# Queries kept as high and low halves once, half of the blocks normalised by GpSimd, x loaded ahead, tail mixing on three engines

## The edit

- Queries: each row is summed and turned once. One tile `q_both` holds a head's high half in 64 partitions and its low half in the other 64; the keys are two tiles, `k_high` and `k_low`, each twice along the partitions. The sum for tile 0, first half, is VectorE's. In blocks 0 and 1 one mask product serves a whole bank.
- Blocks 4 to 7: after the exponential VectorE takes a reciprocal per score job (`inverse`), and GpSimd multiplies P by it before the turns; their `spread` and `scale` are gone. Blocks 0 to 3 keep both.
- Loads: x of tile 0 and `first` are each split over the two queues; `q` waits for its own rows of hT alone (`own_ready`).
- Tail: for tile 1 VectorE mixes experts 0 to 3, ScalarE scales 4 to 7, TensorE sums these with the bias product. The router's weights are normalised after the selection.
- New lists on all engines and named buffers (`SPOTS`) for early stages.

```diff
 NORMED_BY_POOL = {1}
-ROPE_BY_POOL = {1}
+KEYS_BY_POOL = {1}
+QUERIES_BY_POOL = {1}
+SUM_BY_DVE = {(0, 0)}
+DEFERRED = [0, 1, 2, 3]
+RANK = {j: n for n, j in enumerate(j for j in SEQUENCE if j in DEFERRED)}
 MIX_BY_POOL = {0}
+MIX_BY_DVE = 4
...
     "pe": [
+        ("warm", 0, 8), ("warm", 4, 2), ("warm", 7, 6), ("mod", 0), ("xT", 0), ("warm", 8, 3), ("q", 0, 0), ("kv", 0),
+        ("q", 0, 1), ("warm", 6, 8), ("qT", 0, 0), ("xT", 1), ("mod", 1), ("kT", 0), ("qT", 0, 1), ("kv", 1), ("q", 1, 0),
+        ("scores", 0, 0), ("gates",), ("q", 1, 1), ("scores", 0, 1), ("scores", 1, 0), ("kT", 1), ("turn", 0, 0),
+        ("scores", 2, 0), ("pv", 0, 0), ("qT", 1, 0), ("scores", 2, 1), ("turn", 1, 0), ("turn", 1, 1), ("scores", 3, 0),
+        ("pv", 1, 0), ("pv", 1, 1), ("turn", 2, 0), ("turn", 2, 1), ("scores", 3, 1), ("turn", 2, 2), ("qT", 1, 1),
...
+        ("pv", 7, 4), ("pv", 7, 5), ("pv", 7, 6), ("pv", 7, 7), ("bias", 0), ("wo", 1), ("warm", 1, 9), ("norm2T", 1),
+        ("router", 1), ("expert", 1), ("combT", 1), ("bias", 1)],
...
     "dve": [
+        ("stats", 0), ("silu",), ("normed", 0), ("mod", 0), ("stats", 1), ("q", 0, 0), ("q", 0, 1), ("q_sum", 0, 0),
+        ("kv", 0), ("qT", 0, 0), ("mod", 1), ("kT", 0), ("qT", 0, 1), ("scores", 0, 0), ("scores", 0, 1), ("values", 0),
+        ("scores", 1, 0), ("turn", 0, 0), ("recip", 0), ("kT", 1), ("scores", 2, 0), ("o", 0), ("scores", 2, 1),
+        ("turn", 1, 0), ("turn", 1, 1), ("scores", 3, 0), ("qT", 1, 0), ("turn", 2, 0), ("scores", 3, 1), ("recip", 1),
...
     "pool": [
+        ("stats", 0), ("stats", 1), ("normed", 1), ("q", 0, 1), ("kv", 1), ("q", 1, 0), ("q", 1, 1), ("scale",),
+        ("spread", 0), ("spread", 1), ("spread", 2), ("inverse", 4, 0), ("inverse", 4, 1), ("inverse", 4, 2),
+        ("inverse", 4, 3), ("values", 1), ("spread", 3), ("inverse", 5, 0), ("inverse", 5, 1), ("inverse", 5, 2),
+        ("stats2", 0), ("inverse", 5, 3), ("inverse", 6, 0), ("inverse", 6, 1), ("inverse", 6, 2), ("inverse", 6, 3),
+        ("inverse", 7, 0), ("inverse", 7, 1), ("inverse", 7, 2), ("inverse", 7, 3), ("mix", 0), ("stats2", 1)],
 }
...
-        q_rows = sb("q_rows", [T, 2, 2 * PAIRS, DH])
-        k_both = sb("k_both", [2 * DH, BLOCKS, T], f32r)
-        q_high = sb("q_high", [2 * DH, BLOCKS, COLS], f32r)
-        q_low = sb("q_low", [2 * DH, BLOCKS, COLS], f32r)
+        q_rows = sb("q_rows", [T, 2, PAIRS, DH])
+        k_high = sb("k_high", [2 * DH, BLOCKS, T], f32r)
+        k_low = sb("k_low", [2 * DH, BLOCKS, T], f32r)
+        q_both = sb("q_both", [2 * DH, BLOCKS, COLS], f32r)
...
-            sp.dma_start(x_sb[:, in_blocks(0), :], x[:, in_blocks(0), :]).then_inc(loaded["x0"], 16)
-            for h in range(2):
-                sp.dma_start(wq_sb[:, h * BANK:(h + 1) * BANK], wq[:, h * BANK:(h + 1) * BANK]).then_inc(loaded[f"wq{h}"], 16)
+            sp.dma_start(x_sb[:, 0:2, :], x[:, 0:2, :]).then_inc(loaded["x0"], 16)
+            sp.dma_start(first_sb[:, 0:FIRST_HALF], first[:, 0:FIRST_HALF]).then_inc(loaded["first"], 16)
+            sp.dma_start(wq_sb[:, 0:BANK], wq[:, 0:BANK]).then_inc(loaded["wq0"], 16)
+            sp.dma_start(rope_k[:, in_blocks(0)], table_k[:, in_blocks(0)]).then_inc(loaded["rope_k0"], 16)
+            sp.dma_start(wq_sb[:, BANK:2 * BANK], wq[:, BANK:2 * BANK]).then_inc(loaded["wq1"], 16)
             sp.dma_start(x_sb[:, in_blocks(1), :], x[:, in_blocks(1), :]).then_inc(loaded["x1"], 16)
...
-                    queries = slice(quad * T, (quad + 1) * T)
-                    for c0 in range(0, (j + 1) * T, BANK):
-                        c1 = min(c0 + BANK, (j + 1) * T)
-                        parts.append((base + c0, base + c1, q_high[:, j, queries], keys[:, c0:c1]))
-                    for c0 in range(0, (j + 1) * T, BANK):
-                        c1 = min(c0 + BANK, (j + 1) * T)
-                        parts.append((base + c0, base + c1, q_low[:, j, queries], keys[:, c0:c1]))
-                    parts.append((base + j * T, base + (j + 1) * T, ident_r[:], mask_r[:]))
-                banks = [part[0] // BANK for part in parts]
-                for n, (c0, c1, stationary, moving) in enumerate(parts):
-                    last = nc.tensor.matmul(to[:, c0:c1], stationary, moving, start=banks[n] not in banks[:n],
+                    queries = q_both[:, j, quad * T:(quad + 1) * T]
+                    for keys in (high, low):
+                        for c0 in range(0, (j + 1) * T, BANK):
+                            c1 = min(c0 + BANK, (j + 1) * T)
+                            parts.append(((base + c0) // BANK, to[:, base + c0:base + c1], queries, keys[:, c0:c1]))
...
-                    for i in range(PAIRS):
+                    for i in range(PAIRS // 2):
                         last = nc.tensor.transpose(to[:, i * T:(i + 1) * T],
                                                    q_rows[:, g, 2 * i:2 * i + 2].rearrange("p e d -> p (e d)"), ident_sb)
-                        if i % OWN_BLOCKS == OWN_BLOCKS - 1:
-                            last.then_inc(filled, 1)
+                    last.then_inc(filled, 1)
                 elif name == "turn":
                     _, j, kb = stage
                     to, filled = take(stage)
                     for quad in range(QUADS):
-                        if kb == 0:
+                        if kb == 0 and j not in DEFERRED:
+                            for m, (q0, _, _) in enumerate(score_jobs(j)):
+                                if quad == q0:
+                                    pe.wait_ge(probs_ready, inverses_until(j, m))
+                        elif kb == 0:
                             for m, (q0, _, _) in enumerate(score_jobs(j)):
                                 if quad == q0:
                                     wait_taken(pe, ("scores", j, m))
...
                     u = stage[1]
-                    wait_taken(pe, ("spread", SEQUENCE[(u + 1) * OWN_BLOCKS - 1]))
+                    blocks = SEQUENCE[u * OWN_BLOCKS:(u + 1) * OWN_BLOCKS]
+                    pe.wait_ge(o_taken, PLACE[blocks[-1]] + 1)
+                    for j in [j for j in blocks if j in DEFERRED][-1:]:
+                        wait_taken(pe, ("spread", j))
                     pe.wait_ge(wo_scaled, 1)
...
-                    nc.tensor.matmul(to[:, 0:DIM], combT[:], eb_g[:], start=True, stop=True).then_inc(filled, 1)
+                    last = nc.tensor.matmul(to[:, 0:DIM], combT[:], eb_g[:], start=True, stop=stage[1] in MIX_BY_POOL)
+                    if stage[1] not in MIX_BY_POOL:
+                        for n in range(EXPERTS - MIX_BY_DVE):
+                            pe.wait_ge(scaled, (EXPERTS - MIX_BY_DVE) * mixed(stage[1]) + n + 1)
+                            last = nc.tensor.matmul(to[:, 0:DIM], ident_sb, y_act[:, n, :], start=False, stop=n == EXPERTS - MIX_BY_DVE - 1)
+                    last.then_inc(filled, 1)
...
-            act.dma_start(first_sb[:], first).then_inc(loaded["first"], 16)
+            act.dma_start(x_sb[:, 2:4, :], x[:, 2:4, :]).then_inc(loaded["x0b"], 16)
+            act.dma_start(first_sb[:, FIRST_HALF:], first[:, FIRST_HALF:]).then_inc(loaded["firstb"], 16)
             act.dma_start(rope_q[:], table_q).then_inc(loaded["rope_q"], 16)
...
+                elif name == "mix":
+                    u = stage[1]
+                    act.wait_ge(comb_ready, u + 1)
+                    if mixed(u) >= 1:
+                        wait_full(act, ("bias", u - 1))
+                    for n, e in enumerate(range(MIX_BY_DVE, EXPERTS)):
+                        from_ = wait_full(act, ("expert", u), e // 4 + 1)
+                        nc.scalar.mul(y_act[:, n, :], from_[:, e * DIM:(e + 1) * DIM], comb[:, e:e + 1]).then_inc(scaled, 1)
...
-                    for b in range(2):
-                        dve.wait_ge(q_high_ready, 4 * u + 2 * g + b + 1)
-                        last = nc.vector.tensor_tensor(bank_heads(q_low, 2 * DH, u, g, b), bank_of(from_, 2 * DH, b),
-                                                       bank_heads(q_high, 2 * DH, u, g, b), ALU.subtract)
+                    for e in range(2):
+                        dve.wait_ge(q_high_ready, 4 * u + 2 * g + e + 1)
+                        last = nc.vector.tensor_tensor(heads_of(rows_of(1 - e), u, g, e), turned_heads(from_, rows_of(e)),
+                                                       heads_of(rows_of(e), u, g, e), ALU.subtract)
                     last.then_inc(free_of(stage), 1)
+                elif name == "q_sum":
+                    _, u, g = stage
+                    wait_taken(dve, ("q", u, g))
+                    if u >= 1:
+                        wait_full(dve, ("qT", u - 1, g))
+                    nc.vector.tensor_tensor(q_rows[:, g], q_cos[:, g], q_sin[:, g], ALU.add).then_inc(q_sum[u, g], 1)
...
+                    _, j, m = stage
+                    q0, q1, _ = score_jobs(j)[m]
+                    wait_taken(dve, ("scores", j, m))
```

(112 more changed lines are left out.)

168 lines of the change are left out of this document (69 added, 99 removed).

## The computation

```python
h = layernorm(x) * (1 + ca) + sa              # x: (2, 1024, 128); sa..gb = silu(c) @ wmod
q, (k, v) = h @ Wq, split(h @ Wkv)            # 16 heads of 64 share one k and v
q, k = rope(q) * 64 ** -0.5, rope(k)
attn = softmax(causal(q @ k.T))               # per head, 1024 x 1024
x = x + ga * ((attn @ v) @ Wo)
h = layernorm(x) * (1 + cb) + sb
comb = top2_of_softmax(h @ gate_w.T)          # (tokens, 8), zero outside the top 2
x = x + gb * sum_e((h @ expert_w[e].T + expert_b[e]) * comb[:, e])
```

## Baseline

| what | before |
|---|---|
| time, median of 3 (range) | 117.5 us (117.16 to 117.81) |
| profiled execution: time; span of its slowest core (core 4) | 117.19 us; 115.4 us |
| busy in the span: TensorE, VectorE, ScalarE, GpSimd | 99.4, 76.6, 64.8, 38.7 us |
| busy from 13 to 33 us, same order | 16.8, 11.0, 8.2, 14.0 us; granted clock 0.83 |
| busy from 50 to 70 us | 20.0, 17.4, 14.8, 1.8 us; granted clock 1.00 |
| busy from 70 to 90 us | 20.0, 18.1, 16.2, 1.2 us; granted clock 1.00 |
| busy from 99 to 116 us | 9.7, 8.0, 1.7, 1.0 us |
| chain that ended last | TensorE 61%, VectorE 12%, issue 9%, DMA 8%, ScalarE 6% |

### One profiled run, no edit

The page is one execution under the profiler, slowest core; times in us unless marked ns, Lnnn a source line. Parts: engine busy times, 40 slices in busy tenths (PEclk is TensorE's granted clock), DMA queues, the critical chain, the costliest instruction groups (busy, mean ns, idle before and its releaser), DMA issues.

```text
span 115.4 us, 1656 instructions; the slowest of 8 cores (110.3 to 115.4 us)
## 1 busy us (share of the span) xinstructions
PE 99.4 (86%) x533; PEld 75.1 (65%) x533; DVE 76.6 (66%) x180; ACT 64.8 (56%) x145; POOL 38.7 (34%) x41
## 2 busy tenths in 40 slices
PE   4967594978795999999999999999999999959640
PEld 4744274838694978588589988888768655547310
DVE  0064479267458696999588899989997604553492
ACT  2200402347588889978686689789877854300200
POOL 2012395717999999220000122000200195101000
PEclk9999768599999999999999999999999999999999
DMA  1999930000000000000000000000000000000000
GB/s 23 175 260 340 325 118 0 0 3 0 0 6 0 0 3 0 0 0 6 0 0 0 0 0 6 0 0 0 0 3 0 6 0 0 0 23 0 6 0 23
DMA packets 2185, 3.82 MB, mean 33 GB/s; under 512 B 248, under 2 KB 896, under 8 KB 2176
## 3 DMA queue, kind: packets, MB, share of 16 engines
q1 hardware_dynamic: 1744, 3.15, 8.7%
q10 hardware_dynamic: 432, 0.56, 2.4%
HBM read 3.58 MB, written 0.13 MB: 32 GB/s over the span
## 4 chain that ended last, share of the span: by engine, by line
PE 61%; DVE 12%; issue 9%; DMA 8%; ACT 6%; ACTq 1%; POOLq 1%; POOL 0%; DVEq 0%
PE X L406 15%; PE X L504 13%; DMA const_sb<-const_dram 8%; PE O L423 6%; PE O L421 5%; PE O L418 5%; PE X L483 4%; PE X L467 2%; DVE q_low L815 2%; PE X L512 2%; DVE max_neg L719 2%; ACT P L584 2%; PE X L491 2%; DVE P_low L830 2%; PE X L521 2%
## 5 line engine op out<-in xcount | busy, mean ns | idle before, releaser
L584 ACT ACTIVATE P<-X,max_neg 128x128 f32<-128x128 f32 (+7 forms) x32 | 23.7, 743 | 4.9 <-DVE max_neg L719 4.9
L719 DVE TENSOR_REDUCE max_neg<-X 128x1 f32<-128x640 f32 (+7 forms) x23 | 22.7, 986 | 3.1 <-PE X L406 2.8
L830 DVE TENSOR_TENSOR P_low<-X,P_high 128x512 fp32r<-128x512 f32 x30 | 20.0, 684 | 6.6 <-ACT P_high L651 6.4
L651 ACT CAST P_high<-X 128x512 fp32r<-128x512 f32 x30 | 17.2, 587 | 9.8 <-PE X L504 9.7
L504 PE MATMUL X<-first_sb,P 128*128 128x128 f32 x144 | 20.5, 275 | 0.2 <-ACT P L584 0.2
L504 PEld LDWEIGHTS X<-first_sb,P 128*128 128x128 f32 x144 | 16.2, 140 | 5.0 <-issue 2.0
L406 PE MATMUL X<-k_both,q_high 128*128 128x512 f32 (+3 forms) x48 | 15.6, 378 | 0.6 <-DVE q_low L815 0.6
L406 PE MATMUL X<-k_both,q_low 128*128 128x512 f32 (+3 forms) x48 | 14.0, 346 | 0.0
L1019 POOL TENSOR_TENSOR spread<-const_sb,recips 128x256 f32<-128x256 f32 x8 | 4.9, 616 | 26.9 <-DVE recips L825 26.9
L421 PE MATMUL O<-P_high,values 128*128 128x512 f32 x30 | 13.9, 465 | 0.0
L423 PE MATMUL O<-P_low,values 128*128 128x512 f32 x30 | 12.2, 406 | 1.3 <-DVE P_low L830 1.3
(11 more groups left out here) (128 smaller groups left out, 160.7 us busy)
## 6 DMA issues: line engine op xcount, KB each, us to landing
x_sb<-x_dram SPq DMA_DIRECT2D x2, 256.0 KB, 7.8
wq_sb<-wq_dram SPq DMA_DIRECT2D x2, 256.0 KB, 7.7
rope_k<-table_k_dram SPq DMA_DIRECT2D x2, 256.0 KB, 9.7
wo_raw<-wo_dram SPq DMA_DIRECT2D x1, 512.0 KB, 10.1
we_raw<-expert_w_dram SPq DMA_DIRECT2D x1, 512.0 KB, 10.6
first_sb<-first_dram ACTq DMA_DIRECT2D x1, 256.5 KB, 6.2
wmod_sb<-wmod_dram SPq DMA_DIRECT2D x1, 256.0 KB, 9.7
const_sb<-const_dram ACTq DMA_DIRECT2D x1, 164.0 KB, 9.6
```

The source lines that it names most:

```text
L584: last = nc.scalar.activation(P[:, at, quad, 0:width], from_[:, base:base + width], ACT.Exp, bias=max_neg[:, at, quad:quad + 1], accum_out ...
L651: nc.scalar.copy(P_high[n % RING][:], from_[:]).then_inc(probs_high, 1)
L719: nc.vector.tensor_reduce(to, chunks, AX.X, ALU.max, negate=True).then_inc(max_ready, 1)
L830: nc.vector.tensor_tensor(P_low[n % RING][:], X[AT[stage][0]][:], P_high[n % RING][:], ALU.subtract)\
```

## Timing with the edit

The edit saved 6.7% of the run time.

| what | before | after |
|---|---|---|
| time, median of 4 (range) | 117.33 us (117.08 to 117.81) | 109.46 us (109.22 to 109.88) |
| ratio, 95% interval | | 0.9334 (0.9283 to 0.9386) |
| span of the slowest profiled core | 115.4 us (core 4) | 108.1 us (core 1) |
| spans of the eight cores | 110.3 to 115.4 us | 104.0 to 108.1 us |
| busy: TensorE, VectorE, ScalarE, GpSimd | 99.4, 76.6, 64.8, 38.7 us | 96.0, 76.8, 65.3, 55.9 us |

The kernel is 7.9 us faster; 110.8 was forecast. The two profiled executions took 117.19 and 109.88 us, 7.3 us apart. The timelines of the two traces cut the span into four stretches. "Middle" runs from the first score product to the end of the last value product, "wait" from there to the first output projection of tile 1, "end" from there to the end of the span.

The account below looks back on a forecast made before the run. TensorE was taken to bound the kernel from 50 to 90 us, with a waiting chain before and a serial tail behind. Start 3.8, middle 1.5, tail 1.1 and mixing 0.3 make 6.7 off 117.5: 110.8 us, range 107.5 to 114.5.

Parts of the forecast that it names:

- walking VectorE's new list: Start: VectorE's work added up in its new order from 14.3 us to about 24.0; first scores 3.8 us earlier than 28.3.
- the key rotation and sum at 2.8 us: Start: the keys' entry in the walk along VectorE's order before the first scores, put at 2.8 us.
- the 2.07 us it had read for the key sum: Start, kernel before: key sum on VectorE taking 2.07 us beside a GpSimd sum twice as wide as needed.
- rotate both halves of the queries without a pause: Start: the walk's 2.7 us of rotations on VectorE from 14.3 us, with no waiting time listed.
- half a microsecond that it had added to its walk: Start: the walk ended at about 24.0 us, but 24.5 was taken for the first scores.
- four of eight spreads (1.9 us): Middle: four of eight spreads go, two instructions each at 0.48 us on the chain, 1.9 us.
- half of the second tile's turns (1.0 us): Middle: the second tile's turns save another 1.0 us.
- the halving for VectorE: Middle: VectorE, the follower, trades scale multiplies for sixteen small reciprocals, so half the saving counts: 1.5 us.
- the tail's 1.1 us: Tail: last product to output projection falls from 2.6 us to about 1.5 without spread and scale, saving 1.1 us.
- The mixing on three engines: Tail: mixing the experts on three engines saves perhaps 0.3 us.
- The way it could have ended slower: Late blocks: GpSimd's 25 us slow VectorE's memory access, VectorE becomes the bound, turns wait: about 120 us; slower 0.07.

## Looking back

### Why the prediction was right, and where its steps were not

The main cause of the 7.9 us is that each query row is summed and turned once. With the sums and turns done twice and both sums of the first tile on GpSimd, as before the change, but the rest of the new order, the loads and the normalisation kept, the kernel took 114.53 us, a ratio of 0.9707 instead of 0.9334: 4.4 us come back. That run also moved one sum from VectorE to GpSimd. With the sums and turns doubled where they stand, on the engines of the changed kernel, it took 114.88 us and lost about as much (times from 113.5 to 115.6 us). The loss is not the clock's alone either. From ScalarE's start on the first normalised x (hT) to the end of the span, the six cores of the changed kernel that were granted the full clock from 12 to 20 us took 94.2 to 95.6 us. The one core with a mean clock of 1.00 in the first of these two runs took 99.3 us, and the two such cores of the second 97.6 and 99.4. On the slowest cores the lower clock comes on top.

The second cause is GpSimd's normalisation of blocks 4 to 7: with the old spread and scale put back for them the kernel took 111.82 us, 0.9492, or 1.9 us. The two make 6.3 of 7.9 us, if they add; the intervals leave each about a microsecond either way. No run took the rest alone. Its candidates in the traces are two warming products (0.6 us together) that left the middle, 0.4 us less at the end, where the experts are mixed on three engines, and the queries that start 0.50 us after ScalarE begins their hT instead of 1.17 (11.38 to 11.88 us, against 11.73 to 12.90).

**The start.** The prediction had the first scores 3.8 us earlier by walking VectorE's new list. On the slowest cores they came 3.6 us earlier (28.27 to 24.68 us), so the sum held, but not by its own steps: that it came so near is luck. In the middle of the eight cores the gain was 2.2 us (24.1 to 21.9). It took the key rotation and sum at 2.8 us; they took 0.42, 0.41 and 0.99 us, much as on core 0 before the change (0.41, 0.41 and 1.00), so that the 2.07 us it had read for the key sum was what core 4 paid beside GpSimd's query sum; over the eight cores the key sum before took 1.00 to 2.86 us. It had VectorE rotate both halves of the queries without a pause; on the slowest core after the change VectorE waited 2.12 us for the second half, since TensorE's two query products and the key products ran at about half clock, 2.07, 1.91 and 1.92 us, where the undisturbed cores took 1.12 for the first. Two errors of opposite sign met, and half a microsecond that it had added to its walk (24.0 taken as 24.5) without a reason covered what they left. TensorE had been idle for 3.3 us before these products, waiting for ScalarE, which waited for the const load; the granted clock from 12 to 20 us was 0.63 on this core and 1.00 on six of the eight.

That also tells why the loads of x ahead of the rest did nothing: on that core x was normalised and turned by 7.9 us, but ScalarE took it up at 11.4, behind the copies that need const. With the loads put back as they were the kernel took 110.18 us, a ratio of 0.9312, the same within the intervals. The prediction gave the early x no term of its own, rightly.

**The middle.** It was said that four of eight spreads (1.9 us) and half of the second tile's turns (1.0 us) leave TensorE's list, and that half of it, 1.5 us, would count. The middle shrank by 2.4 us on core after core. The term was too small by 0.9 us and wrong in two ways: two of the four spreads stood behind the last product, where the tail's 1.1 us counted them already, and the halving for VectorE had no ground, since TensorE stayed the bound (20.0 and 19.8 us busy of 20). On the slowest core of each trace TensorE was busy for 68.2 us of the middle after the change instead of 70.0, and idle for 1.7 instead of 2.2. Two spreads (1.0 us), half of the turns (2.1 us busy to 1.2) and two warming products (0.6 together) left it. The new order also moved query products and the gates into it (2.2 us) and key and value products out of it (1.1). These rows overlap, so they add up only roughly.

**The tail.** 1.1 us were forecast between the last product and the projection, from 2.6 to 1.5; 2.46 became 1.55, 0.9 us. From the start of the spread, which overlaps the last product, the rows give the 2.6. The mixing on three engines was put at 0.3 us; from the projection to the end the span lost 0.4.

**The way it could have ended slower** was that GpSimd's 25 us of multiplies slow VectorE. They took 24.9 us, and the row that mattered did not move: the low half of P, which reads PSUM and one tile of SBUF, took 685 ns in the mean against 684. The contention is real, but for other operands: with an extra query sum on VectorE, which reads two SBUF tiles, one of two equal sums took 1.53 us instead of 0.68 beside GpSimd. It stayed in the start of the changed kernel: on three of its cores the single query sum, beside GpSimd's normalisation, took 1.42 to 1.57 us, on the other five 0.68. This agrees with the Trainium skill, "GPSIMD Engine Reference", section "Specifications", which names contention with VectorE's instructions that have two SBUF inputs or run in a mode of two ports. "SBUF — State Buffer", section "Terms", in the Trainium skill, calls the shared pair of ports exclusive for a whole instruction: in the rows of the run with the extra sum VectorE's sum was issued at 15.05 and ended at 16.58, 0.55 us after GpSimd's multiply had ended at 16.03. That fits it.

### What to carry to other kernels

Ahead of a bound stretch, look for work done at twice the needed width: here a sum and a turn of duplicated rows set the start of everything, and keeping them once was worth more than moving half of the normalisation to an idle engine. An earlier load gained nothing here, while the engine that takes the data up had an instruction ahead of it in its list that waits for a later load. When a stage is moved in a fixed order, read its waits before reading its price: the same normalisation put back cost 3.2 or 1.9 us by the place of two small products.

### What the runs showed of the hardware that was not expected

A late core can lose twice. On core 1 of the changed kernel TensorE waited 3.3 us ahead of the first query product, which then took 2.07 us instead of 1.12; the mean granted clock from 12 to 20 us was 0.63, with the lower of the two levels (1.2 GHz) in part of it. From ScalarE's start on hT to the first scores this core took 13.3 us, the six cores granted 1.00 there 10.9 to 12.3. So the spread of the const loads over the cores, about 2.7 us (ScalarE took up const at 8.5 us on core 0 and at 11.2 on core 7), became 4.1 us at the first scores. The length of the wait does not tell which core falls. The same product on core 5 and on core 7 of the changed kernel:

```profile
11.81 2.07 PE L508 MATMUL X<-wq_sb,hT_own 128*128 128x512 f32 x2 [1.33 <-ACT hT_own L647]
...
12.10 1.13 PE L508 MATMUL X<-wq_sb,hT_own 128*128 128x512 f32 x2 [1.22 <-ACT hT_own L647]
```

Nearly the same wait was followed by the lower clock on one and not on the other, and with the sums and turns twice and all on GpSimd one core waited 2.70 us and then took 1.13 us. What decides it stays open.

A tiny VectorE instruction can also be held by GpSimd: the scaling of the router's eight weights, 128x8 from SBUF with one tile and one column, took 1,606 ns in the middle, while GpSimd normalised, and 0.23 us in the tail. It ended at 80.63 us, 0.04 us after GpSimd's multiply (78.70 to 80.59), and it took as long on all eight cores (1,606 to 1,615 ns). Groups of VectorE from 50 to 90 us after the change:

```profile
L961 DVE TENSOR_SCALAR comb<-comb_raw,e_rec 128x8 f32<-128x8 f32 x1 | 1.6, 1606 | 0.0
```

It stands in no wait of TensorE there.
